# Attention steps taken per pair of units, with sums in a PSUM bank of their own and the values' bias folded into the output bias

**Profile.** The page is one execution under the profiler, slowest core; times in us unless marked ns, Lnnn a source line. Parts: engine busy times, 40 slices in busy tenths (PEclk is TensorE's granted clock), DMA queues, the critical chain, the costliest instruction groups (busy, mean ns, idle before and its releaser), DMA issues.

```text
span 287.6 us, 10124 instructions
## 1 busy us (share of the span) xinstructions
PE 244.8 (85%) x3811; PEld 171.0 (59%) x3811; DVE 217.9 (76%) x452; ACT 219.7 (76%) x399; POOL 135.8 (47%) x286
## 2 busy tenths in 40 slices
PE   1836888998898998989999899998998788887995
PEld 1523544766666666665666666676666455554865
DVE  6887886989789797887988899888997776313323
ACT  5327296897978879788798887988879688799940
POOL 8450723836336173363846738466275163420500
PEclk9975899999999999999999999999999999999999
DMA  6085965433446335452433424324244000000112
GB/s 202 10 189 145 254 139 169 134 97 100 128 131 147 101 98 132 128 132 61 109 98 82 114 56 119 98 71 115 60 113 109 10 5 6 3 2 0 36 53 59
DMA packets 34223, 27.44 MB, mean 95 GB/s; under 512 B 4904, under 2 KB 33920, under 8 KB 34176
## 3 DMA queue, kind: packets, MB, share of 16 engines
q1 hardware_dynamic: 32678, 25.54, 34.1%
q10 hardware_dynamic: 1498, 1.26, 1.9%
HBM read 6.46 MB, written 1.06 MB: 26 GB/s over the span
## 4 chain that ended last, share of the span: by engine, by line
PE 39%; ACT 23%; issue 12%; DVE 11%; POOL 9%; DMA 4%; SPq 1%; ACTq 1%; POOLq 0%; DVEq 0%
PE all_ps L469 8%; ACT probs L739 6%; PE all_ps L534 6%; ACT normed L705 6%; PE keyed_ps L520 5%; POOL parts L1117 4%; PE all_ps L576 4%; PE score_ps L495 4%; PE all_ps L565 3%; PE all_ps L557 3%; DVE rest L924 3%; DMA stack_k<-parts 3%; ACT parts L719 3%; DVE normed L909 2%; POOL parts L1115 2%
## 5 line engine op out<-in xcount | busy, mean ns | idle before, releaser
L932 DVE TENSOR_REDUCE neg_max<-score_ps 128x8 f32<-128x1024 f32 x96 | 117.3, 1222 | 18.8 <-PE score_ps L495 17.9
L739 ACT ACTIVATE probs<-keyed_ps 128x1024 f32<-128x1024 f32 x96 | 98.3, 1024 | 18.7 <-PE keyed_ps L520 14.5
L534 PE MATMUL all_ps<-probs,values 128*32 128x128 f32 x1536 | 54.4, 277 | 0.9 <-ACT probs L739 0.5
L534 PEld LDWEIGHTS all_ps<-probs,values 128*32 128x32 f32 x1536 | 37.9, 109 | 17.7 <-issue 8.9
L520 PE MATMUL keyed_ps<-stack_q,stack_k 64*128 64x128 bf16 x768 | 37.8, 217 | 6.0 <-ACT probs L739 5.6
L495 PE MATMUL score_ps<-stack_k,stack_q 62*128 62x128 bf16 x768 | 38.2, 219 | 5.5 <-DMA stack_k<-parts 1.9
L1102 POOL CAST max_parts<-neg_max 128x16 bf16<-128x16 f32 x48 | 9.8, 204 | 64.3 <-DVE neg_max L932 64.3
L495 PEld LDWEIGHTS score_ps<-stack_k,stack_q 62*128 62x128 bf16 x768 | 23.9, 95 | 16.1 <-issue 10.8
L520 PEld LDWEIGHTS keyed_ps<-stack_q,stack_k 64*128 64x128 bf16 x768 | 23.6, 94 | 16.4 <-ACT probs L739 13.8
L1085 POOL TENSOR_TENSOR rstd<-var_eps,minus_half 128x4 f32<-128x4 f32 x24 | 24.4, 1016 | 18.2 <-DVE var_eps L897 18.0
L469 PE MATMUL all_ps<-normed_t,w_qk 128*128 128x512 f32 x48 | 28.8, 694 | 0.0
(11 more groups left out here) (104 smaller groups left out, 402.1 us busy)
## 6 DMA issues: line engine op xcount, KB each, us to landing
stack_q<-parts SPq DMA_DIRECT2D x72, 128.0 KB, 2.5
stack_k<-parts SPq DMA_DIRECT2D x66, 128.0 KB, 2.8
gate<-gate_d SPq DMA_DIRECT2D x16, 128.0 KB, 3.2
stack_q<-max_rows SPq DMA_DIRECT2D x96, 4.0 KB
xs<-in_x_dram SPq DMA_DIRECT2D x4, 256.0 KB, 3.3
cs<-in_ctx_dram SPq DMA_DIRECT2D x4, 256.0 KB, 4.1
out_dram<-xs SPq DMA_DIRECT2D x8, 128.0 KB, 1.8
stack_k<-parts ACTq DMA_DIRECT2D x6, 128.0 KB, 3.6
```

The source lines that it names most:

```text
L534: mm = pe.matmul(ps[QUAD * a:QUAD * (a + 1), c * T:(c + 1) * T], values[:, u // PER % STACKS, u % PER * PAIRS + CP * c + a, 2 * e:2 * e + ...
L739: act.activation(probs[:, n % 3, :], keyed_ps[:, :, :].rearrange("t e n -> t (e n)"), ACT.Exp, scale=float(D) ** -0.5).then_inc(probs_read ...
L932: dve.tensor_reduce(neg_max[:, u % 2, :, CP * c:CP * (c + 1)], score_ps[:, :, :].rearrange("t e (a k) -> t e a k", k=T), AX.X, ALU.max, ne ...
```

**Starting point.**

| | before |
|---|---|
| median of 3 runs | 292.2 us (290.17 to 292.95) |
| profiled execution, span from the first to the last instruction | 287.6 us |
| mean granted TensorE clock | 0.976 |
| busy: PE | 244.8 us (85%), 3811 matmuls |
| busy: DVE | 217.9 us (76%), 452 instructions |
| busy: ACT | 219.7 us (76%), 399 instructions |
| busy: POOL | 135.8 us (47%), 286 instructions |
| chain of waits, shares of the span | PE 39%, ACT 23%, issue 12%, DVE 11%, POOL 9%, DMA 4% |

**Reference program.**

```python
def _L0_xcond_ref(x_q, x_kv, t_vec, Wq, bq, Wkv, bkv, Wp, bp, ...):
    q = (xq @ Wq + bq).reshape(B, Lq, nh, dh)
    kv = (xkv @ Wkv + bkv).reshape(B, Lkv, 2, nh, dh)
    k, v = kv[:, :, 0], kv[:, :, 1]
    scores = jnp.einsum('bqhd,bkhd->bhqk', q, k) / jnp.sqrt(jnp.float32(dh))
    attn = jax.nn.softmax(scores, axis=-1)
    out = jnp.einsum('bhqk,bkhd->bqhd', attn, v).reshape(B, Lq, H)
    return x_q + (out @ Wp + bp)
# _L1_xcond_ref: x = x + gate_a * (self attention @ W_proj + b_proj)
#                x = x + (cross attention @ W_cproj + b_cproj)
#                x = x + gate_m * (gelu(x_norm2 @ W_mlp1 + b_mlp1) @ W_mlp2 + b_mlp2)
```

**Patch.**

`DUO = 2` units share one step in everything but `scores`, `keyed_scores`, `row_max`, `exponentials` and `attend`: splitting, transposing and copying the maxima, copying and transposing the sums, the division, the transposition of its result, the projection and the additions. A pair's maxima are split in the tick of its second unit's `row_max` and turned in the next one, and its sums are copied once both units have attended. The sums have one PSUM bank of their own, which holds a pair; the other steps share three. `attn_t` is copied without the bias of the values: that bias goes through the output projection once per attention (`fold_bias`) and is added to `b_out` (`add_folded`). The move of a group's first parts of q is issued a tick later, behind the maxima, and some of the MLP's first matmuls are a tick earlier or later. The diff is cut to its core: the declarations of larger tiles, the order of uses that assigns the banks, and GpSimd's additions over pairs are left out.

```diff
 UNITS = LAYERS * B
...
-RINGS = (("all", 4),)
-RING_KINDS = (("attn", "max", "turn", "proj", "out", "cond", "mod", "bias", "late", "norm", "q", "k", "v", "gate", "up", "down"),)
+RINGS = (("all", 3), ("sums", 1))
+RING_KINDS = (("max", "turn", "proj", "out", "cond", "mod", "bias", "late", "norm", "q", "k", "v", "gate", "up", "down",
+               "fold"), ("attn",))
...
+        UP_AT = (41, 42, 43, 44, 45, 45, 46, 47, 48, 49, 49, 50, 51, 52, 52, 53)
         DOWN_AT = (49, 50, 51, 51, 53, 54, 55, 56)
         GELU_AT = (48, 49, 51)
...
+        def duo(u):
+            return u // DUO if unit(u) and u % DUO == 0 else None
...
             def move_max(u):
-                sp.wait_ge(max_row_ready, u + 1)
+                sp.wait_ge(max_row_ready, u // DUO + 1)
                 if u >= PER * STACKS:
                     sp.wait_ge(keyed_done, 2 * (u - PER * STACKS) + 2)
                 j = u % PER
                 for e in range(2):
                     sp.dma_start(stack_q[HALF * e + SROWS:HALF * (e + 1), u // PER % STACKS, :, T * j:T * (j + 1)],
-                                 max_rows[2 * PAIRS * e:2 * PAIRS * (e + 1), u % 2, :]).then_inc(max_landed[u % 4], 16)
+                                 max_rows[2 * PAIRS * (2 * (u % DUO) + e):2 * PAIRS * (2 * (u % DUO) + e + 1), u // DUO % 2, :]).then_inc(max_landed[u % 4], 16)
...
-                g = attention(front(tick, -8))
+                if duo(tick + 1) is not None:
+                    move_max(tick + 1)
+                    move_max(tick + 2)
+                g = attention(front(tick, -7))
                 if g is not None:
                     move_parts(g, 0, False)
-                if unit(tick + 2):
-                    move_max(tick + 2)
...
-            def turn_max(u):
-                pe.wait_ge(max_split, 2 * (u + 1))
-                if u == 0:
+            def turn_max(p):
+                pe.wait_ge(max_split, 2 * (p + 1))
+                if p == 0:
                     pe.wait_ge(consts_ready, 6)
-                pe.transpose(take("max", u)[:, 0:T // 2].bitcast(BF16),
-                             max_parts[:, u % 2, :, :, :, :].rearrange("t k e i p -> t (k e i p)"),
+                pe.transpose(take("max", p)[:, 0:T // 2].bitcast(BF16),
+                             max_parts[:, p % 2, :, :, :, :].rearrange("t k e i p -> t (k e i p)"),
                              ident_b[:, :]).then_inc(max_ps, 1)
...
-                ps = take("attn", u) if c == 0 else bank("attn", u)
+                ps = take("attn", u // DUO) if c == 0 and u % DUO == 0 else bank("attn", u // DUO)
+                c0 = 2 * T * (u % DUO) + c * T
                 for e in range(2):
                     for a in range(CP):
...
-            def turn_summed(u):
-                pe.wait_ge(summed_ready, u + 1)
-                ps = take("out", u)
-                for i in range(2):
-                    mm = pe.transpose(ps[:, i * 128:(i + 1) * 128], summed[:, u % 2, i, :], ident[:, :])
+            def turn_summed(p):
+                pe.wait_ge(summed_ready, p + 1)
+                ps = take("out", p)
+                for i in range(2 * DUO):
+                    mm = pe.transpose(ps[:, i * 128:(i + 1) * 128], summed[:, p % 2, i, :], ident[:, :])
                 mm.then_inc(turned_ps, 1)
-            def turn_attn(u):
-                pe.wait_ge(attn_ready, u + 1)
-                pe.transpose(take("turn", u)[:, 0:T], attn[:, u % 2, :], ident[:, :]).then_inc(attn_t_ps, 1)
-            def project_out(u):
-                w = (wp0, wproj, wcproj)[u // B]
-                if u % B == 0:
-                    pe.wait_ge(loaded[("wp", "wB", "wC")[u // B]], (16, 32, 48)[u // B])
-                pe.wait_ge(attn_t_ready, u + 1)
-                pe.matmul(take("proj", u)[:, 0:H], attn_t[:, u % 2, :], w[:, :], start=True, stop=True).then_inc(proj_ps, 1)
+            def turn_attn(p):
+                pe.wait_ge(attn_ready, p + 1)
+                ps = take("turn", p)
+                for k in range(DUO):
+                    mm = pe.transpose(ps[:, k * T:(k + 1) * T], attn[:, p % 2, k, :], ident[:, :])
+                mm.then_inc(attn_t_ps, 1)
+            def project_out(p):
+                w = (wp0, wproj, wcproj)[p // LAYER_DUOS]
+                pe.wait_ge(attn_t_ready, p + 1)
+                ps = take("proj", p)
+                for k in range(DUO):
+                    mm = pe.matmul(ps[:, k * H:(k + 1) * H], attn_t[:, p % 2, k, :], w[:, :], start=True, stop=True)
+                mm.then_inc(proj_ps, 1)
+            def fold_bias(s):
+                w = (wp0, wproj, wcproj)[s]
+                pe.wait_ge(bias_rep_ready, 1)
+                pe.wait_ge(loaded[("wp", "wB", "wC")[s]], (16, 32, 48)[s])
+                pe.matmul(take("fold", s)[:, 0:H], bias_rep[:, s, :], w[:, :], start=True, stop=True).then_inc(fold_ps, 1)
...
             for tick in range(FIRST, LAST):
                 if unit(tick - 1):
                     attend(tick - 1, 1)
+                p = duo(tick + 1)
+                if p is not None:
+                    turn_max(p)
                 if unit(tick + 3) and tick + 3 > 0:
                     scores(tick + 3, 0)
                 if unit(tick):
                     keyed_scores(tick, 0)
-                if unit(tick + 2):
-                    turn_max(tick + 2)
...
-                if unit(tick - 2):
-                    project_out(tick - 2)
+                p = duo(tick - 3)
+                if p is not None:
+                    project_out(p)
...
-                if unit(tick - 1):
-                    turn_summed(tick - 1)
+                p = duo(tick - 2)
+                if p is not None:
+                    turn_summed(p)
                 if unit(tick):
                     keyed_scores(tick, 1)
...
-                    turn_attn(tick - 1)
+                p = duo(tick - 2)
+                if p is not None:
+                    turn_attn(p)
...
+                for s in range(LAYERS):
+                    if FOLD_AT[s] == tick:
+                        fold_bias(s)
                 if unit(tick):
                     attend(tick, 0)
...
-            def copy_summed(u):
-                act.wait_ge(attn_done, 2 * u + 2)
-                if u >= 2:
-                    act.wait_ge(turned_ps, u - 1)
-                act.activation(summed[:, u % 2, :, :].rearrange("p s t -> p (s t)"), bank("attn", u)[:, 0:2 * T],
+            def copy_summed(p):
+                act.wait_ge(attn_done, 2 * DUO * (p + 1))
+                if p >= 2:
+                    act.wait_ge(turned_ps, p - 1)
+                act.activation(summed[:, p % 2, :, :].rearrange("p s t -> p (s t)"), bank("attn", p),
                                ACT.Copy).then_inc(summed_ready, 1)
-            def attn_with_bias(u):
-                act.wait_ge(attn_t_ps, u + 1)
-                if u >= 2:
-                    act.wait_ge(proj_ps, u - 1)
-                r = R_V[u // B]
-                act.activation(attn_t[:, u % 2, :], bank("turn", u)[:, 0:T], ACT.Identity,
-                               bias=bcol[:, r:r + 1]).then_inc(attn_t_ready, 1)
+            def copy_attn_t(p):
+                act.wait_ge(attn_t_ps, p + 1)
+                if p >= 2:
+                    act.wait_ge(proj_ps, p - 1)
+                act.activation(attn_t[:, p % 2, :, :].rearrange("h k t -> h (k t)"), bank("turn", p)[:, 0:DUO * T],
+                               ACT.Copy).then_inc(attn_t_ready, 1)
...
-                if unit(tick - 1):
-                    copy_summed(tick - 1)
+                p = duo(tick - 2)
+                if p is not None:
+                    copy_summed(p)
+                p = duo(tick - 3)
+                if p is not None:
+                    copy_attn_t(p)
                 if unit(tick):
                     exponentials(tick, 0)
...
-                if unit(tick - 1):
-                    attn_with_bias(tick - 1)
...
-            def copy_max_rows(u):
-                dve.wait_ge(max_ps, u + 1)
-                if u >= 2:
-                    max_rows_landed(dve, u - 2)
-                dve.tensor_copy(max_rows[:, u % 2, :], bank("max", u)[0:2 * HEADS, 0:T // 2].bitcast(BF16)).then_inc(max_row_ready, 1)
-            def divide(u):
-                dve.wait_ge(turned_ps, u + 1)
-                o = bank("out", u)[:, 0:2 * T].rearrange("t (h d) -> t h d", d=HALFQ)
-                dve.reciprocal(r_sum[:, u % 2, :], o[:, :, D]).then_inc(sum_inv, 1)
-                dve.wait_ge(sum_inv, u + 1)
-                if u >= 2:
-                    dve.wait_ge(attn_t_ps, u - 1)
-                dve.tensor_tensor(attn[:, u % 2, :].rearrange("t (h d) -> t h d", d=D), o[:, :, 0:D],
-                                  r_sum[:, u % 2, :].unsqueeze(2).broadcast_to([T, HEADS, D]),
+            def copy_max_rows(p):
+                dve.wait_ge(max_ps, p + 1)
+                if p >= 2:
+                    max_rows_landed(dve, DUO * (p - 2))
```

(164 more changed lines are left out.)

28 lines of the change are left out of this document (16 added, 12 removed).

**After the run.** Run time went up by 5.4%.

The kernel after takes 309.01 us (median of 5 runs, 307.09 to 313.62), against 292.2 us (median of 5, 290.17 to 296.46); the ratio is 1.0538, with a 95% interval of 1.0476 to 1.0599. The forecast was 281 us.

What follows compares the result with a forecast made beforehand. TensorE, busy about 93% of each 4.44 us unit, was taken to set the pace; 0.23 us saved per unit over 48 units gave 11 us, less below 1 us for folding the bias: 281 us, range 271 to 290.5.

Steps and rivals of the forecast that it cites:

- TensorE sets the pace: Steady stretch: TensorE, busy about 93% of 4.44 us per unit, bounds it; shorter waits for ScalarE and VectorE give 0.23 us.
- The sum: Small steps per unit: ScalarE loses 0.26 us, VectorE 0.35, TensorE at least 0.12; 0.23 us taken, 48 x 0.23 = 11 us.
- The mean durations: Small steps per unit: sums' copy 90 ns less, turned result's 170, maxima's copy 100, reciprocal 100, product and addition 150 (guessed).
- Latency to the last addition of a layer is not longer: End of a layer: no added latency, since the last pair ends in the same step as its last unit did.
- The contrary case: Maxima turned late, transfers one step less, three shared banks: TensorE waits 0.15 us more per unit, 7 us; slower, chance 0.11.
- the folded bias costs below 1 us: Output projection's bias: three extra matmuls and additions that fold it cost below 1 us.

**Why the forecast of 281 us was wrong.**

The forecast said that the kernel would gain 11 us, 0.23 us in each of 48 units, since fewer and larger small steps take work from engines that were busy 84 to 93% of the time. The kernel lost 17 us, 292.2 to 309.01.

- **The main cause is the order around the maxima, now split, transposed and moved once per pair.** A pair's transpose waits for the second unit's row maximum, and it has to reach the first unit's keyed scores one step of the pipeline after; before, each unit had two. The change also put GpSimd's split of the maxima behind a 1.02 us inverse root, and at times a 0.72 us addition, that had stood behind it, and TensorE stood 12.3 us ahead of the transposes where it had stood 5.4, with scores and keyed scores held behind it. With nothing but the split put back ahead of these two steps the kernel took 299.55 us (3.1% more than before instead of 5.4%, so some 6.5 us less), and TensorE's wait there was 3.4 us. With the maxima alone paired in the kernel before, split behind the inverse root as well, it took 302.99 us (4.3% more), and with the maxima alone unpaired in the new kernel 296.64 (2.05% more than before).
- **The failing step was "TensorE sets the pace, and of its roughly 0.33 us idle per unit a part goes with the waits for the other two".** Idle time per unit did not shrink, it grew: in a group of four units at full clock from 1.15 to 2.79 us, 0.29 to 0.70 us per unit, and the group takes 19.24 us where it took 17.78. The sum counted durations and left out the latency from the last row maximum to the transpose.
- **The mean durations were about right, but the engines' busy time fell by less.** The copy of the sums takes 598 ns per pair (299 per unit, from 385), that of the turned result 374 (187, from 364), the copy of the maxima 217 (109, from 201), the reciprocal 350 (175, from 246). Yet per unit, in the same group, ScalarE is busy 0.13 us less, where the forecast had 0.26, VectorE 0.19, where it had 0.35, and TensorE 0.05, where it had at least 0.12. Part of the reason is that the recorded durations of successive instructions overlap: a row maximum on VectorE runs from 155.83 to 157.04 us and the next instruction starts at 156.96. How much of the difference that explains was not worked out. And the engines that save the time then wait longer: ScalarE now waits 39.1 us for keyed scores, 14.5 before.
- **"Latency to the last addition of a layer is not longer" did not hold at the end.** From the end of the last exponentials to the end of the last attention's last addition it takes 5.85 us before and 7.33 us with the outputs in pairs and the split put back, and to the last instruction 27.3 and 29.6 us. With the maxima alone in pairs (27.3 us) or the separate bank alone (27.8 us) that stretch is at most 0.5 us longer. Whether the paired steps or the moved matmuls of the MLP lengthen it was not separated.
- **The contrary case was named, but with its condition half right and its chance at 0.11.** It had a pair's maxima turned only after the second unit, transfers with one step less, and three shared banks; it gave 299 us. The stop came ahead of the transpose, mostly from GpSimd's order, and only where the transpose was placed behind scores and keyed scores, and its copy behind a row maximum, did the transfers become the wait (6.9 and 9.3 us, at 310.67 and 305.8 us).
- **Three shared banks were not free either.** Put alone into the kernel before, they cost 3.45% (300.03 us), as the transposes of the sums wait for the copy of the maxima to give its bank back. In the new kernel that wait is not among the longer ones, but with the maxima unpaired the rest of the change still costs 2.05% (1.3 to 2.8). Of these 6 us part lies at the end, as said above; what of the remainder is the bank and what the paired steps' place was not separated. With bank, paired outputs and maxima per unit TensorE stood 5.3 us ahead of value products for the exponentials, 0.5 before.
- **The clock took a part.** TensorE stopped for 2.02 us behind the split, up to 59.50 us, and from 60 to 70 us the granted clock was 0.84 on average; it stopped for 1.62 us ahead of scores, up to 109.41 us, and from 110 to 120 us the clock was 0.83. Each is a mixture of the levels 1.2 and 2.4 GHz. The Trainium skill, "TensorE: Matmul & The Clock Gate", What's actually happening, says that "the default state is throttled, and activity releases the throttle"; the trace agrees, as TensorE was busy 7.14 and 7.30 us of the 10 us windows ahead of the two dips, and in the execution with the split put back 8.55 and 9.60 us, with a clock of 1.00 behind them. The execution of 307.09 us has a mean clock of 0.961 over its span of 305.3 us, the profiled one of before 0.976 over 287.6, so 0.039 x 305.3 - 0.024 x 287.6 = 5 us is an upper estimate of what it took, if all of that time had been matmul time. The first dip follows a stop for the split; what released TensorE from the second stop the profile does not show. So the clock's part overlaps with that of the stops, and how far was not separated.
- **That the folded bias costs below 1 us** was not tried by itself.

**What to carry to other kernels.**

Batching small steps in a software pipeline takes slack from the first item of the batch: before counting saved instructions, write down for that item the chain from its last input to its first reader (here row maximum, split, transpose, copy, 2.73 us of DMA, keyed scores) and compare it with the time the schedule leaves. Then look, on each in-order engine of the chain, at what stands ahead of each link; here a 1.02 us step, at times with a 0.72 us one, on an engine busy 39% of the span cost some 6.5 us, more than the 3 to 4 us that pairing the outputs seems to have given back. Where a step is moved as well as batched, its new place is a change of its own: keep its old order on each engine first. Where a batch needs a buffer of its own, price the smaller pool without the batching first.

**What the runs showed of the hardware that was not expected.**

An engine that is busy 39% of the span (GpSimd, 122.2 us of 311.8) can hold up the busiest one by the order of its steps and not by its load: with one step of its program moved, TensorE's wait for it fell from 12.3 to 3.4 us. The Trainium skill, "PSUM — Partial Sum Buffer", Engine vs sequencer instructions, says that ScalarE, VectorE and GpSimd run their queues strictly first in, first out; the trace agrees: at 157.20 us GpSimd runs the inverse root, though the split's input was ready from 157.04.

Larger small steps took hardly longer than small ones here: the copy of the maxima on twice the partitions takes 217 ns against 201, and the copy of the turned result with twice the columns 374 against 364.
